# Local attention: tiles split on GpSimd, one last product for two tiles, odd heads' probabilities summed on VectorE

### What does this kernel compute?

```python
h = shift_token(x)                     # second half of the features, one token later
qkv = h @ wqkv
q, k, v = jnp.split(qkv, 3, axis=-1)
q, k, v = (to_heads(q), to_heads(k), to_heads(v))
q = l2norm(q) * qs
k = l2norm(k) * ksc
q, k = rotary_xpos(q, k)
o = local_attention(q, k, v)
# in local_attention, bk and bv hold a window and the one before it:
sim = jnp.einsum('bhwid,bhwjd->bhwij', bq, bk)
sim = jnp.where(mask, -jnp.finfo(sim.dtype).max, sim)
attn = jax.nn.softmax(sim, axis=-1)
out = jnp.einsum('bhwij,bhwjd->bhwid', attn, bv)
...
x = x + o @ wo
```

### What does the change do?

The split of a tile moves from VectorE to GpSimd, behind its two normalisations; the copy becomes an addition of a zero. The odd heads' exponentials run without the accumulator, and VectorE sums their probabilities with a reduction ahead of the reciprocal. oT holds two tiles; the product with the output weights and the sum into Z run once for two tiles, at the odd one, 256 columns wide. The waits follow.

```diff
@@ -985,6 +985,7 @@
     NT, X = B * TILES, 4
     NP = LH // 2
     HALO = WIN
+    SUMMED_BY_DVE = (1,)
     ROUNDS = range(-5, NT + 2)
     with ExitStack() as ctx:
         sb = lambda n, s, d=F32: ctx.enter_context(nc.sbuf_tensor(f"{n}_l{layer}", s, d))
@@ -1000,6 +1001,7 @@
         ss = sb("ss", [P, 2 * LH])
         lg = sb("lg", [P, 2 * LH])
         r = sb("r", [P, X, 2 * LH])
+        zero = sb("zero", [P, 1])
         qT = sb("qT", [P, NP, P])
         kT = sb("kT", [P, NP, HALO + X * P])
         v = sb("v", [P, X, CH])
@@ -1010,12 +1012,12 @@
         sums = sb("sums", [P, 2, NP])
         rs = sb("rs", [P, 2, NP])
         pT = sb("pT", [P, 2, CH])
-        oT = sb("oT", [P, NP, P])
+        oT = sb("oT", [P, NP, 2, P])
         qk_ps = ps("qk_ps", (P, 2, CH))
         s_ps = ps("s_ps", (P, 2, CH))
         v_ps, ta_ps, tb_ps, o_ps = ps("v_ps"), ps("ta_ps"), ps("tb_ps"), ps("o_ps")
 
-        ready = sem("lready")
+        ready, zeroed = sem("lready"), sem("zeroed")
         zt_hi, zt_ready = sem("zt_hi"), sem("zt_ready")
         qk_ready, qk_copied, sq_ready, summed, ss_ready, lg_ready, r_ready = (
             sem("qk_ready"), sem("qk_copied"), sem("sq_ready"), sem("summed"), sem("ss_ready"), sem("lg_ready"), sem("r_ready"))
@@ -1028,6 +1030,7 @@
         mx_done = [sem(f"mx{e}_done") for e in range(2)]
         nm_ready = [sem(f"nm{e}_ready") for e in range(2)]
         exp_done = [sem(f"exp{e}_done") for e in range(2)]
+        sums_done = [sem(f"sums{e}_done") for e in range(2)]
         rs_ready = [sem(f"rs{e}_ready") for e in range(2)]
         pn_ready = [sem(f"pn{e}_ready") for e in range(2)]
         pt_ready = [sem(f"pt{e}_ready") for e in range(2)]
@@ -1138,8 +1141,10 @@
                 for e in range(2):
                     pe.wait_ge(pt_copied[e], t + 1)
                 pe.wait_ge(v_shifted[x], 32 * (t // X) + (32 if t < NT - 1 else 16))
-                if t >= 1:
-                    pe.wait_ge(z_done, t)
+                if t % 2:
+                    pe.wait_ge(oT_ready, t)
+                elif t:
+                    pe.wait_ge(z_done, t // 2)
                 for q in range(NP):
                     for win, vals in ((0, vs), (1, v)):
                         at = P * q + 64 * win
@@ -1150,11 +1155,12 @@
                 mm.then_inc(o_ready, 1)
 
             def product(t):
-                if not real(t):
+
+                if not real(t) or t % 2 == 0:
                     return
                 pe.wait_ge(oT_ready, t + 1)
                 for q in range(NP):
-                    mm = pe.matmul(o_ps[:, 0:P], wo[:, q, :], oT[:, q, :], start=(q == 0), stop=(q == NP - 1))
+                    mm = pe.matmul(o_ps[:, 0:2 * P], wo[:, q, :], oT[:, q, :, :].rearrange("p a t -> p (a t)"), start=(q == 0), stop=(q == NP - 1))
                 mm.then_inc(wo_ready, 1)
 
             pe.wait_ge(ready, 1)
@@ -1180,9 +1186,12 @@
                     act.wait_ge(pt_ready[e], t)
                 for q in range(NP):
                     h = 2 * q + e
-                    ins = act.activation(pb[:, e, q, :], s_ps[:, e, P * q:P * q + P], ACT.Exp,
-                                         bias=nm[:, e, q:q + 1], scale=r[:, t % X, h:h + 1],
-                                         accum_out=sums[:, e, q:q + 1])
+                    dst, src = pb[:, e, q, :], s_ps[:, e, P * q:P * q + P]
+                    bias, scale = nm[:, e, q:q + 1], r[:, t % X, h:h + 1]
+                    if e in SUMMED_BY_DVE:
+                        ins = act.activation(dst, src, ACT.Exp, bias=bias, scale=scale)
+                    else:
+                        ins = act.activation(dst, src, ACT.Exp, bias=bias, scale=scale, accum_out=sums[:, e, q:q + 1])
                 ins.then_inc(exp_done[e], 1)
 
             def copy_qk(t):
@@ -1246,9 +1255,9 @@
                 if not real(t):
                     return
                 act.wait_ge(o_ready, t + 1)
-                if t >= 1:
-                    act.wait_ge(wo_ready, t)
-                act.activation(oT[:, :, :].rearrange("p q t -> p (q t)"), o_ps[:, :], ACT.Copy).then_inc(oT_ready, 1)
+                if t >= 2:
+                    act.wait_ge(wo_ready, t // 2)
+                act.activation(oT[:, :, t % 2, :], o_ps[:, :].rearrange("p (q t) -> p q t", q=NP), ACT.Copy).then_inc(oT_ready, 1)
 
             act.preload_act_table_set("natural_log_exp_and_others")
             for i in ROUNDS:
@@ -1266,16 +1275,6 @@
 
         @block.vector
         def _(dve):
-            def split_tile(t):
-                if not real(t):
-                    return
-                if t >= 2:
-                    dve.wait_ge(v_ready, t - 1)
-                z = m.Z[:, zoff(t):zoff(t) + P]
-                dve.tensor_copy(zt[:, t % 2, 0, :], z).then_inc(zt_hi, 1)
-                dve.wait_ge(zt_hi, t + 1)
-                dve.tensor_tensor(zt[:, t % 2, 1, :], z, zt[:, t % 2, 0, :].bitcast(F32), ALU.subtract).then_inc(zt_ready, 1)
-
             def turn_cos(t):
 
                 if not real(t):
@@ -1329,15 +1328,19 @@
                 if not real(t):
                     return
                 dve.wait_ge(exp_done[e], t + 1)
+                if e in SUMMED_BY_DVE:
+                    dve.tensor_reduce(sums[:, e, :], pb[:, e, :, :], AX.X, ALU.add).then_inc(sums_done[e], 1)
+                    dve.wait_ge(sums_done[e], t + 1)
                 dve.reciprocal(rs[:, e, :], sums[:, e, :]).then_inc(rs_ready[e], 1)
 
             def add_to_z(t):
-                if not real(t):
-                    return
-                dve.wait_ge(wo_ready, t + 1)
+
+                if not real(t) or t % 2 == 0:
+                    return
+                dve.wait_ge(wo_ready, (t + 1) // 2)
                 for rows, o in ((slice(0, 64), 0), (slice(64, P), 1)):
-                    z = m.Z[rows, zoff(t) + o:zoff(t) + o + P]
-                    ins = dve.tensor_tensor(z, z, o_ps[rows, 0:P], ALU.add)
+                    z = m.Z[rows, zoff(t - 1) + o:zoff(t - 1) + o + 2 * P]
+                    ins = dve.tensor_tensor(z, z, o_ps[rows, 0:2 * P], ALU.add)
                 ins.then_inc(z_done, 1)
 
             def carry_halo(t):
@@ -1352,7 +1355,6 @@
                 squares(i + 2)
                 turn_cos(i + 2)
                 reciprocal(1, i)
-                split_tile(i + 5)
                 maxima(0, i + 1)
                 carry_halo(i + 1)
                 rotate(i + 2)
@@ -1369,6 +1371,16 @@
                 pool.wait_ge(rs_ready[e], t + 1)
                 p = pb[:, e, :, :]
                 pool.tensor_tensor(p, p, rs[:, e, :].unsqueeze(2).broadcast_to([P, NP, P]), ALU.mult).then_inc(pn_ready[e], 1)
+
+            def split_tile(t):
+                if not real(t):
+                    return
+                if t >= 2:
+                    pool.wait_ge(v_ready, t - 1)
+                z = m.Z[:, zoff(t):zoff(t) + P]
+                pool.tensor_tensor(zt[:, t % 2, 0, :], z, zero[:, :].broadcast_to([P, P]), ALU.add).then_inc(zt_hi, 1)
+                pool.wait_ge(zt_hi, t + 1)
+                pool.tensor_tensor(zt[:, t % 2, 1, :], z, zt[:, t % 2, 0, :].bitcast(F32), ALU.subtract).then_inc(zt_ready, 1)
 
             def turn_sin(t):
 
@@ -1383,10 +1395,13 @@
                 pool.tensor_tensor(o[:, :, :, lo], q[:, :, :, hi], table(1, t % TILES, lo), ALU.mult)
                 pool.tensor_tensor(o[:, :, :, hi], q[:, :, :, lo], table(1, t % TILES, hi), ALU.mult).then_inc(sin_done, 1)
 
+            pool.memset(zero[:, :], 0.0).then_inc(zeroed, 1)
+            pool.wait_ge(zeroed, 1)
             for i in ROUNDS:
                 turn_sin(i + 2)
                 normalise(0, i)
                 normalise(1, i)
+                split_tile(i + 5)
 
 
 def add_mlp(nc, m, layer, out=None, meanwhile=None):
```

### What does the profiler show before the change?

One profiled execution on the slowest core, in us unless ns is written; L12 is line 12 of the kernel. 1 busy time (PEld: TensorE's weight loads), 2 busy tenths in 40 slices (PEclk: granted clock), 3 DMA queues, 4 the chain that ended last, 5 costly groups with the idle time before them and its releaser, 6 DMA issues. The chain is left out here.

```text
span 2126.5 us, 40890 instructions
## 1 busy us (share of the span) xinstructions
PE 1994.0 (94%) x15261; PEld 1553.0 (73%) x15325; DVE 1559.7 (73%) x2744; ACT 1578.4 (74%) x3961; POOL 834.2 (39%) x620
## 2 busy tenths in 40 slices
PE   5999999999999999999999996899998889999968
PEld 3777878878787787877777772677775557777745
DVE  6566676666666666666666665899995669999957
ACT  4676777777777777777777765899997449999962
POOL 2343433333333333333333332455553325555520
PEclk9999999999999999999999997899999989999999
DMA  4000000000000110100010001111110101111101
GB/s 143 9 18 16 11 16 16 19 14 13 16 16 16 14 16 16 16 16 11 19 16 16 16 11 57 31 30 28 32 32 14 52 16 31 27 31 31 29 1 40
DMA packets 88632, 51.73 MB, mean 24 GB/s; under 512 B 69954, under 2 KB 73452, under 8 KB 87860
## 3 DMA queue, kind: packets, MB, share of 16 engines
q1 hardware_dynamic: 88436, 49.12, 10.2%
HBM read 28.65 MB, written 2.36 MB: 15 GB/s over the span
## 5 line engine op out<-in xcount | busy, mean ns | idle before, releaser
L711 ACT ACTIVATE p32A<-scA,nm 128x896 f32<-128x896 f32 (+3 forms) x256 | 244.6, 956 | 249.5 <-DVE nm L805 243.3
L876 POOL TENSOR_TENSOR qh<-qf,zero 128x512 fp32r<-128x512 f32 x128 | 133.3, 1042 | 521.6 <-DVE qf L773 519.5
L803 DVE TENSOR_TENSOR scA<-scA,nat 128x128 f32<-128x128 f32 x256 | 76.7, 300 | 292.7 <-PE scA L512 291.1
L805 DVE TENSOR_REDUCE nm<-scA 128x1 f32<-128x896 f32 (+3 forms) x256 | 262.3, 1025 | 8.8
L725 ACT ACTIVATE ptA<-turned 128x512 f32<-128x512 f32 (+3 forms) x512 | 245.6, 514 | 11.7 <-PE turned L550 11.7
L550 PE MATMUL turned<-ident,p32A 128*128 128x128 f32 x1664 | 247.7, 278 | 1.0 <-ACT ptA L725 1.0
L884 POOL TENSOR_TENSOR ot<-oh,rb 64x1024 f32<-64x1024 f32 x63 | 150.5, 2389 | 240.6 <-DMA rb<-denominators 223.7
L1183 ACT ACTIVATE pb_l<-s_ps_l,nm_l,r_l 128x128 f32<-128x128 f32 x512 | 228.8, 468 | 13.0 <-DVE nm_l L1326 10.9
L550 PEld LDWEIGHTS turned<-ident,p32A 128*128 128x128 f32 x1664 | 186.2, 140 | 68.0 <-issue 64.4
L562 PE MATMUL po<-ptA,v 128*64 128x256 f32 (+1 forms) x1792 | 227.5, 364 | 0.0
L1371 POOL TENSOR_TENSOR pb_l<-pb_l,rs_l 128x512 f32<-128x512 f32 x128 | 160.2, 1251 | 128.7 <-DVE rs_l L1332 128.7
(11 more groups left out here) (202 smaller groups left out, 5374.3 us busy)
## 6 DMA issues: line engine op xcount, KB each, us to landing
rb<-denominators SPq DMA_DIRECT2D x63, 256.0 KB, 3.9
vs_l<-v_l SPq DMA_DIRECT2D x126, 128.0 KB, 2.3
X<-in_xT_dram SPq DMA_DIRECT2D x1, 2048.0 KB
tab_of<-in_rot_dram SPq DMA_DIRECT2D x2, 1024.0 KB
out_dram<-X SPq DMA_DIRECT2D x8, 256.0 KB, 2.0
w<-in_qkv_dram SPq DMA_DIRECT2D x1, 1536.0 KB, 7.7
w<-in_wqkv_dram SPq DMA_DIRECT2D x2, 768.0 KB
denominators<-rcp SPq DMA_DIRECT2D x63, 4.0 KB
```

Source lines behind the costliest of these rows:

```text
L711: act.activation(dst, all_scores(s, t), ACT.Exp, bias=nm[:, s, u % 2:u % 2 + 1], accum_out=den[:, e, t:t + 1]).then_inc(exp_done[s], 1)
L805: dve.tensor_reduce(nm[:, s, u % 2:u % 2 + 1], all_scores(s, t), AX.XY if t == 4 else AX.X, ALU.max, negate=True).then_inc(mx_ready[s], 1)
```

### What were the times without the change?

| | |
|---|---|
| time before | 2139.54 us (median of 3, 2138.82 to 2140.24) |
| profiled execution | 2128.32 us, its span 2126.5 us |
| TensorE (PE) busy | 1994.0 us, 94% of the span |
| VectorE (DVE) busy | 1559.7 us, 73% |
| ScalarE (ACT) busy | 1578.4 us, 74% |
| GpSimd (POOL) busy | 834.2 us, 39% |
| exponentials of local attention (L1183), with their accumulator reads | 512 instructions of 128x128, 228.8 us |
| normalisation by GpSimd (L1371) | 128 instructions, 160.2 us, mean 1251 ns |
| first and last start of these exponentials | 1343.6 and 2028.4 us |

### What happened to the run time?

Run time stayed within half a per cent, up by 0.21%.

| | before | changed |
|---|---|---|
| median of 15 runs | 2137.28 us (2134.07 to 2140.9) | 2141.78 us (2138.85 to 2147.11) |
| ratio to before, 95% interval | | 1.0021 (1.0014 to 1.0028) |
| profiled span | 2126.5 us | 2145.3 us |
| one round, mean of 24 in the middle of a layer | 9.06 and 9.05 us | 9.19 and 9.20 us |
| first copy of the projections (ScalarE) to last sum into Z, by layer | 306.5 and 306.6 us | 310.3 and 310.2 us |

The change costs 4.5 us. About 14 us of the difference between the two profiled spans lie ahead of the changed stages (the last mean of the layernorm before them begins at 1311.2 and 1325.0 us), in code that is the same, and the medians don't show them; so rounds are compared here and not spans. From the first copy to the start of the last sum the two local attentions take 3.7 and 3.5 us longer.

What follows compares the result with a forecast made beforehand. VectorE bounds the 9.03 us round; without the split the bound passes to TensorE at 8.67 us, plus 0.07 is 8.74 us. Saving 0.29 x 64 = 19 us gives 2139.5 - 19 = 2121 us, range 2110 to 2135.

Steps and rivals of the forecast that it cites:

- VectorE sets the round before: Local-attention rounds before the change: VectorE bounds the 9.03 us round, being busy for 8.85 us of it.
- TensorE's floor of 8.67 us: Local-attention round after the change: TensorE becomes the bound, at 9.03 us less its 0.36 us wait for the product with r.
- VectorE's net load of 8.3 us: VectorE per round: 9.03 less 1.27 for the split, plus 0.68 for the sum, less 0.15 for Z, gives 8.3 us.
- 0.15 us a tile less for the joint sum into Z: VectorE's sum into Z, once in two tiles at twice the width, saves about 0.15 us a tile.
- 0.07 us a round for the joint product's place: TensorE: the whole product in every second round delays the odd heads' scores by 0.8 us there; 0.07 us added per round.
- ScalarE 0.8 us less: ScalarE per round: four accumulator reads dropped, 0.8 of 8.95 us if each takes an estimated 0.2 us.
- GpSimd's 0.9 us more: GpSimd, busy 5.04 us a round, gains about 0.9 us for the split's two operations, in a stretch where it is idle.
- The rival: GpSimd stretches VectorE's two-operand instructions; TensorE awaits the product with r in odd rounds: 0.3 us more, about 2159 us; slower 0.07.

### Why was the prediction wrong?

The forecast was 2121 us (2110 to 2135) with 0.87 for faster; the change measured 2141.78 us against 2137.28, ratio 1.0021.

**The main cause.** The move of the split to GpSimd alone gives the 19 us that were forecast for the whole change, and each of the other two parts takes them back. With the split moved alone the program took 2128.13 us against 2147.22 (ratio 0.991) and a round fell from 9.06 to 8.75 us. Adding the joint product to that put the round at 9.07 us (ratio 0.9991). Adding VectorE's sum to it instead put it at 9.39 us (1.0049), and both together at 9.20 us (1.0021). These are two different losses: VectorE and GpSimd wait for each other, so that VectorE is busy for 9.64 of 9.82 us in the odd rounds (those with the joint product), and the joint product makes long and short rounds in which a different engine is full each time.

**VectorE sets the round before (held).** The forecast took the round of 9.03 us as VectorE's. Taking the split off it, alone, left it 7.63 us busy and the round 8.66 us.

**TensorE's floor of 8.67 us (held, but not for the change).** The forecast took off TensorE's one wait of 0.36 us. With the split moved alone rounds took 8.66 us. ScalarE, with all its sums, is full there too, busy 8.63 of 8.66 us. In the changed kernel TensorE didn't become the bound of every round: in the odd ones, 9.82 us long, VectorE was busy for 9.64 us and TensorE for 9.27.

**VectorE's net load of 8.3 us (the step that failed).** The forecast added and subtracted durations: less 1.27 for the split, 0.68 more for the sum, 0.15 less for the joint sum into Z. In the changed kernel VectorE was busy 9.64 us of an odd round of 9.82, and 7.97 of an even one of 8.63, 8.8 us in the mean. With the last product run for each tile again the round was 9.42 us, all of it VectorE's, and the 1.0 us above the sum of its durations stood in the trace as waits for GpSimd: the product of 4 numbers a partition took 0.53 and 0.82 us instead of 0.16 and 0.20, and the stretch from the rotation's start to the next reduction of the squares 4.97 instead of 4.38 us.

The sum caused this at a distance. Its own 0.68 us would have fitted: with the split moved alone VectorE was busy for 7.63 of 8.66 us. It stands ahead of the odd heads' reciprocal, so GpSimd normalised later, split in the very moment of the rotation, waited for it, and began the sine part 0.75 us behind the rotation, where it was 0.14; VectorE's next products waited for both halves of that. This order is read from the traces. That the place matters was also tried: the whole change with the split put between GpSimd's normalisations, the same work, took 8.99 us a round instead of 9.20, and ratio 0.9988. The same without the joint product, where VectorE's waits are largest, was not run.

The trace of before had the sign of it, and the forecast even read it: the split's subtraction of 1.12 us ended just behind a GpSimd instruction. It was then used only as a rival, with no price in the sum. The Trainium skill, page SBUF — State Buffer, section "SBUF: two separate sides", states the rule: a VectorE instruction in a two-port mode, or one with two SBUF inputs against a GpSimd instruction that reads SBUF, shares one port pair with GpSimd by an exclusive lock, and whoever starts first holds it for the whole instruction. The traces agree: the 4-number product that started 0.01 us behind a GpSimd instruction of 1.30 us took 1.30 us.

**0.15 us a tile less for the joint sum into Z (no gain where it was counted).** With the joint product alone, the sum into Z is gone from the even rounds, and the small product behind it took 0.82 us instead of 0.20, ending with GpSimd's first sine half. What VectorE saves between the rotation and the product with r it waits out for GpSimd.

**0.07 us a round for the joint product's place (the other step that failed, more than four times too small).** The forecast said that TensorE saves nothing, which held: the joint product took 1.89 us for two of 1.06 us. But it took the extra 0.8 us of every second round as nearly made up in the round between. It is not made up. With the split moved, the joint product and all sums on ScalarE, TensorE is full in the odd round, 9.40 of 9.40 us. In the even round it has 8.06 us of work, but ScalarE needs 8.61 us, so that round ends at 8.64 us. The mean of the pair is 9.02 us, not 8.67, although TensorE's mean load over the pair is 8.73 us and ScalarE's no more. Added to the moved split the joint product cost 0.32 us a round, added to the kernel before 0.09 us (ratio 1.0041).

**ScalarE 0.8 us less (half of it there).** Four exponentials with their reads take 1.74 us from start to next start, without reads 1.39 us. The reads of 0.2 us lie mostly under the next exponential; 0.35 us come off. The 228.8 us from which the forecast worked are those of the 512 exponentials without the reads, which the profile counts as instructions of their own.

**GpSimd's 0.9 us more (size held, its waits were left out).** Free of waits the split's two instructions took 0.40 and 0.46 us on GpSimd, 0.86 us a tile. But GpSimd was busy for 110 us more in the whole program, 1.7 us a tile, as it waits for VectorE too.

**The rival (slower because GpSimd stretches VectorE, and because the alternating product makes TensorE wait for the product with r in every odd round).** Its direction came true, at 0.14 us a round instead of 0.3; it was given 0.07, too little. Its first mechanism was at work. Its second was not: in 16 rounds in the middle of the first layer TensorE waited for the product with r for 0.7 us in all, in the kernel before for 1.2 us. In the odd round looked at it waited 0.39 us for ScalarE's copy of oT ahead of the joint product. With the split moved, the joint product and all sums on ScalarE, it did wait for the product with r, but in the even round (0.43 us).

**What came together by luck.** In the changed kernel the two losses overlap: joint product and sum cost 0.45 us a round over the moved split, not 0.32 + 0.64. The joint product spares VectorE something where VectorE is the bound (9.39 to 9.20 us). Which instruction gives that was not isolated, and the forecast had no such term.

### What carries over to other kernels?

Where VectorE and GpSimd both work on SBUF, price VectorE's load with its waits for GpSimd, not by adding durations (the profile shows these waits as busy time): find which VectorE instruction ends with a GpSimd one, and ask when that will start after the change. In a pipeline with two or three nearly full engines, work done for two rounds in one makes the long round the full engine's and the short round the next one's, and the mean of the two maxima (9.02 us here) is above the larger of the two engines' mean loads (8.73 us). Try the parts of a change one by one, and expect a part's worth to depend on the others: here the moved split was worth 0.9% alone, 0.5% with the joint product and 2% with the joint product and the sum, and all three together cost 0.2%.

### What did the runs show of the hardware?

- A VectorE product of 4 numbers a partition with both inputs in SBUF took from 0.16 to 1.30 us, by whether a GpSimd instruction was under way. A `tensor_scalar` of 16 numbers took 1.00 us instead of 0.17 for the same reason. Reductions didn't wait: the sum took 0.68 us, and the reduction of the squares 1.21 us, with GpSimd at work or not. The products fit the lock of the page SBUF — State Buffer of the Trainium skill, named above, for instructions with two SBUF inputs; whether the `tensor_scalar` ran in a two-port mode no run shows. The profile counts the wait as busy time of the engine that waits.
- GpSimd waits as well: an addition of 128x128 took 0.40 us alone and 1.46 us when it began 0.01 us behind VectorE's rotation.
- ScalarE's accumulator read shows 0.19 to 0.28 us in the profile, and costs about 0.09 us to the next instruction.
- At a granted clock of 1.00 the product of 4 x 128 columns took 1.06 us and that of 4 x 256 columns 1.89 us, with the same weights loaded. In the changed kernel's last tile the granted clock was 0.50, the level of 1.2 GHz, and the same product took 3.78 us; TensorE had been busy for 2.63 us of the 5.00 us just ahead of it, where the granted clock was 0.70 in the mean.
